# All batches transposed by TensorE, and the row butterfly of batch 1 given back to VectorE

## The chip, the cores and the metric

The kernel runs on one core of one Trainium2 chip. Its time is the device time of one execution in microseconds (us), as the median of several runs. Everything is fp32.

## The reference

The input x is (8, 64, 256, 256): batch, channel, rows, columns. Two layers are added onto it, each behind a group norm (`_gn`: mean and variance over groups of 2 channels and all pixels):

```python
x = x + _L0_conv_ref(_gn(x), w_LL, b_LL, w_LH, b_LH, w_HL, b_HL, w_HH, b_HH)
x = x + _L1_conv_ref(_gn(x), weights1, weights2)
```

Layer 0 is a Haar transform along W and H, one 64x64 channel mix for each of the four bands, and the inverse. Layer 1 is a cosine transform over both axes, of which only 2 x 32 rows and 32 columns of modes are kept, each with its own 64x64 channel matrix, and the cosine transform back:

```python
x_dct = _dct1_2d(x)
low = jnp.einsum('bixy,ioxy->boxy', x_dct[:, :, :m1, :m2], weights1)
high = jnp.einsum('bixy,ioxy->boxy', x_dct[:, :, -m1:, :m2], weights2)
...
return _dct1_2d(out_full)
```

Both layers are linear but for the norms, and the norm of the second layer follows from second moments of the input. So one pass over x can collect the moments (a Gram matrix of the channels) and the low modes.

## The kernel before

It has three stages, one after the other on the same memory.

**Stage one** (to about 611 us, with a tail to about 655 us) reads x once, as `xt`, in 128 steps of 1 MB: 8 batches of 16 chunks (`STEPS = B * CHUNKS`), numbered n = 16 b + k. Two chunks are a pair, d = n // 2, 8 pairs to a batch. **Stage two** multiplies the modes by the spectral weights. **Stage three** reads x again, mixes it, adds the inverse transform and stores.

In stage one, with the columns on the partitions:

- **SyncE** (`load`, L328) loads each chunk into one of four raw buffers, once the pair before last has left it.
- **VectorE** (`butterfly(d)`) forms sums and differences. A full pair takes two steps of two instructions each on 128x2048 elements: the row butterfly into `t` (L576), after which the raw buffer is free (`raw_read`), and the channel-side one from `t` into `hat` (L583). A pair listed in `PLAIN` (`{0: (1, 3, 5), 1: (1, 4)}`: pair numbers within a batch) takes one step only (L570), straight from the raw buffer into `hat`; the missing butterfly is made good by TensorE. `hat` holds two pairs: the step that writes it waits until TensorE is through with the pair before last (`aw_done`, 2 d - 2).
- **TensorE** takes for each chunk its Gram matrix (`gram`, L740, 64 matmul records) and the transform along W (`along_w`, L764, 8 records), which goes to the bank `ps_aw`. For a plain chunk it needs 96 records in place of 64 (`gram_plain`, L710 to L716, summed in `ps_both` and folded in by `merge`), and 16 in place of 8 (L756).
- **ScalarE** (`take_w`) copies `ps_aw` out. In batches 1 to 7 it copies into `a[b % 2]` (L1011).

Each batch's transform along H then runs in `rounds`, woven into the chunks of the next batch: 16 turns (`turn`, L781, four 128x128 transpositions on TensorE each, copied out by ScalarE, L1022), 8 waves (`along_h`, L793) and 2 mixes (L804). Two rounds go with each of the chunks k = 0 to 11, one with each of k = 14 and 15. The last batch has its rounds after the chunks, shared by ScalarE and VectorE.

**Batch 0 has no turns** (`BY_MEMORY = (0,)`). ScalarE copies its `ps_aw` into one of four staging places (L1004), issues a DMA of it to the scratch tensor `a_scr` in memory (L1006), 256 KB for each of the 16 chunks, and SyncE loads it back transposed in 16 DMAs (`load_turned`, L342), two behind each load of a chunk k = 8 to 15 of batch 1. Its waves and mixes run in k = 7 to 15 of batch 1.

The small steps on moments (L484 to L543) run on VectorE between butterflies, at fixed chunks; POOL computes two powers for each batch. The order of each engine's work is written out by hand, and semaphores alone tie the engines.

Of the kernel before, what the change touches and what calls it, by code (L numbers as in the profile page):

```python
# [6 lines left out]
F32 = mybir.dt.float32  # L7
# [4 lines left out]
P = 128  # L12
B, C, H, W = 8, 64, 256, 256
MODES = 32
HP, WP = H // 2, W // 2
K2 = 2 * MODES
CHUNK = 8
# [12 lines left out]
ROUNDS = TURNS + WAVES + MIXES  # L30
STAGES = 4
BY_MEMORY = (0,)
PITCH = HP * C + 1024
PLAIN = {0: (1, 3, 5), 1: (1, 4)}
PLAIN_BATCHES = sorted(PLAIN)
# [63 lines left out]
def build(nc, xt, x, mix_t, biases, weights, constants, out):  # L99
    spec_scr = nc.dram_tensor("spec_scr", (QUADS, 2, C, B, 4 * MODES), F32, kind="Internal").ap()  # L100
    a_scr = nc.dram_tensor("a_scr", (len(BY_MEMORY), P, PITCH), F32, kind="Internal").ap()
    f_scr = nc.dram_tensor("f_scr", (MODES, 2, B, 2, MODES, MODES), F32, kind="Internal").ap()
    with ExitStack() as ctx:
        def sem(name):
            return ctx.enter_context(nc.semaphore(name))
# [80 lines left out]
        plain2 = [hat2[i][:, :, :, :].rearrange("p (r s) j c -> p r s j c", s=2) for i in range(2)]  # L186
        staged = [wlh3[:, 2 * i:2 * i + 2, :, :].rearrange("p b s m -> p (b s m)") for i in range(STAGES)]
        hat = [hat2[i // 2][:, i % 2 * 16:i % 2 * 16 + 16].rearrange("p (r s) i c -> p r s i c", s=2)
# [21 lines left out]
        both_read = sem("both_read")  # L210
        a_stored = [sem(f"a_stored{i}") for i in range(STAGES)]
        a_in = [sem(f"a_in{w}") for w in range(WAVES)]
        aw_done = sem("aw_done")
# [44 lines left out]

        def first_round(b):
            return TURNS if b in BY_MEMORY else 0  # L260

        def rounds_before(b):
            return sum(ROUNDS - first_round(i) for i in range(b))

        def rounds_done(b, q):
            return rounds_before(b) + q + 1 - first_round(b)
# [5 lines left out]
        def staged_before(n):  # L272
            return sum(m // CHUNKS in BY_MEMORY for m in range(n))

# [38 lines left out]

        def a_rows(b, w, i):
            at = C * (w // 4) + MODES * i + w % 4 * 8
            return (a[b % 2][:, at:at + 8, :],
                    a_scr[BY_MEMORY.index(b), at:at + 8, 0:HP * C].rearrange("m (r c) -> r m c", c=C))

        block = ctx.enter_context(nc.Block())

        @block.sync
        def _(sp):
# [11 lines left out]

            def load_turned(b, w):
                if w == 0:
                    for i in range(STAGES):
                        sp.wait_ge(a_stored[i], 16 * (CHUNKS // STAGES) * (BY_MEMORY.index(b) + 1))
                    if b >= 2:
                        sp.wait_ge(x_done, rounds_done(b - 2, TURNS + WAVES - 1))  # L340
                for i in range(2):
                    sp.dma_start(*a_rows(b, w, i)).then_inc(a_in[w], 16)  # L342

            def spectral_weights(slot):
# [8 lines left out]
            for n in range(STEPS):  # L353
                b, k = divmod(n, CHUNKS)
                if k == 8 and b >= 2:
                    store_spectrum(b - 2)
                load(n)
                if k >= 8 and b - 1 in BY_MEMORY:
                    load_turned(b - 1, k - 8)
            sp.wait_ge(x_done, rounds_done(B - 2, TURNS + WAVES - 1))  # L360
# [112 lines left out]
        def _(dve):  # L473
# [149 lines left out]
            gram_moments(B - 1)  # L623
            for i in range(STAGES):
                dve.wait_ge(a_stored[i], 16 * (CHUNKS // STAGES) * len(BY_MEMORY))
            for q in range(1, ROUNDS, 2):
# [72 lines left out]
        def _(pe):  # L699
# [69 lines left out]
            def taken(b, count):  # L769
                if b < B - 1:  # L770
                    pe.wait_ge(x_read, rounds_before(b) + count - first_round(b))
# [12 lines left out]
            def along_h(b, w):  # L784
                if b in BY_MEMORY:
                    pe.wait_ge(a_in[w], 32 * (BY_MEMORY.index(b) + 1))
                elif w == 0:
                    taken(b, TURNS)
                s = w // 4
                for col in range(8):  # L790
                    kw = w % 4 * 8 + col
                    for i in range(2):
                        ins = pe.matmul(round_bank(b, TURNS + w)[C * i:C * i + C, col * K2:(col + 1) * K2],  # L793
                                        a[b % 2][:, C * s + MODES * i + kw, :], tab("dh")[:, i * K2:(i + 1) * K2],
                                        start=True, stop=True)
                return ins
# [12 lines left out]
            def round_(b, q):  # L809
                if b == B - 1 and q >= 4:  # L810
                    taken(b, q - 3)
                elif b == B - 1 and q >= 2:
                    pe.wait_ge(aw_read, STEPS)
                elif q >= first_round(b) + 2:
                    taken(b, q - 1)
                elif b > 0:
                    taken(b - 1, ROUNDS - 1 + q - first_round(b))
# [37 lines left out]
            for n in range(STEPS):  # L855
                b, k = divmod(n, CHUNKS)
                if b > 0 and k == 3:
                    moments(b - 1)
                if b > 0 and k == 7:
                    quadratic(b - 1)  # L860
                if b > 0 and k == 9:
                    energies(b - 1)
                if b > 0 and k == 11:
                    moments1(b - 1)
                gram(n)
                if k == 13 and b in PLAIN:
# [6 lines left out]
                if b > 0 and not by_memory and k in (14, 15):  # L873
                    round_(b - 1, 24 + k - 14)
                along_w(n)
                if by_memory and k == 15:
                    round_(b - 1, ROUNDS - 1)
                if b > 0 and not by_memory and k < 12:
                    round_(b - 1, 2 * k + 1)
# [109 lines left out]
        def _(act):  # L989
# [60 lines left out]
            for n in range(STEPS):  # L1050
# [3 lines left out]
                if b in PLAIN and k == 2 * PLAIN[b][-1] + 2:  # L1054
                    copy_both(b)
                by_memory = b - 1 in BY_MEMORY
                if by_memory and k >= 7:
                    take_round(b - 1, TURNS + k - 7)
                if b > 0 and not by_memory and k < 12:
                    take_round(b - 1, 2 * k)  # L1060
                if b > 0 and not by_memory and k in (14, 15):
                    take_round(b - 1, 24 + k - 14)
                take_w(n)
                if by_memory and k == 15:
                    take_round(b - 1, ROUNDS - 1)
                if b > 0 and not by_memory and k < 12:
                    take_round(b - 1, 2 * k + 1)
# [99 lines left out]
```

## Time and profile before

| | |
|---|---|
| median of 3 runs | 1424.18 us (1421.71 to 1425.61) |
| profiled execution | 1427.4 us, span 1425.4 us, mean granted clock 0.973 |
| TensorE busy | 1317.9 us (92%) |
| VectorE busy | 1142.8 us (80%) |
| ScalarE busy | 471.9 us (33%) |
| DMA moved | 464.45 MB, mean 326 GB/s |
| of it `a_scr` | 16 stores and 16 loads of 256 KB |

The span is the time from the first to the last instruction of one profiled execution. A busy share says little here, as the stages have different limits: each stage is to be read by itself. In the rows below, a line such as `DVE L576 ... x2 [2.78 <-DMA lh<-xt]` is two instructions of VectorE from line 576, before which the engine was idle for 2.78 us until a DMA into `lh` landed. PE is TensorE's matmul side, PEld its weight load, DVE VectorE, ACT ScalarE, SPq the DMA queue of SyncE. `lh` is the large region that holds raw buffers, `hat` and `a` alike. Times in windows and timelines count from the span's start.

### The profile page before, as it was taken

How to read it: one execution, taken by the hardware profiler on the slowest of the kernel's cores; microseconds unless marked ns; L12 is line 12 of the kernel's file. 1: busy time of each engine (PE TensorE's matmuls, PEld its weight loads, DVE VectorE, ACT ScalarE, POOL GpSimd, SP SyncE). 2: the span in 40 equal slices, each digit the busy share in tenths (PEclk: the TensorE clock that was granted, in tenths of full speed). 3: DMA queues.
4: the chain of work that ended last, by engine and by line, in shares of the span. 5: the costliest groups of instructions: out<-in, count | busy, mean ns of one | idle time of the engine just before them, and what ended most of it. 6: DMA issues, size and time to landing. Idle time of an engine off the chain costs nothing.

```text
span 1425.4 us, 47360 instructions
## 1 busy us (share of the span) xinstructions
PE 1317.9 (92%) x21610; PEld 1014.9 (71%) x21610; DVE 1142.8 (80%) x1435; ACT 471.9 (33%) x812; POOL 345.4 (24%) x156
## 2 busy tenths in 40 slices
PE   4989999999999999987458999999999999999997
PEld 3667776767677676766356778878777787877776
DVE  6898999999999999954115877877787787778787
ACT  0112454535353534441102333333333333333322
POOL 0000000000000000010013444444444444444443
PEclk9999999999999999998777999999999999999999
DMA  7889756656665656497978999999999999999997
GB/s 294 330 310 298 272 208 249 233 205 232 237 225 210 251 224 221 179 380 270 363 289 292 425 395 425 409 411 418 406 424 396 423 417 408 409 405 388 394 411 296
DMA packets 90202, 464.45 MB, mean 326 GB/s; under 512 B 24804, under 2 KB 32100, under 8 KB 38932
## 3 DMA queue, kind: packets, MB, share of 16 engines
q1 hardware_dynamic: 64804, 314.69, 58.2%
q10 hardware_dynamic: 25200, 146.75, 25.4%
q8 instruction: 169, 2.77, 0.8%
q14 instruction: 29, 0.24, 0.0%
HBM read 314.94 MB, written 146.28 MB: 324 GB/s over the span
## 4 chain that ended last, share of the span: by engine, by line
PE 53%; DVE 37%; DMA 5%; issue 3%; SPq 0%; POOL 0%; ACT 0%; DVEq 0%; POOLq 0%
PE ps_o L940 33%; DVE t L576 17%; DVE lh L583 16%; PE ps_o L957 10%; PE ps_h L927 4%; DMA lh<-weights 3%; DMA lh<-xt 2%; PE ps_f L907 1%; PE ps_gram L740 1%; DVE lh L570 1%; PE ps_aw L756 1%; PE ps_x L804 1%; PE ps_aw L764 0%; DMA xr<-x 0%; PE ps_x L793 0%
## 5 line engine op out<-in xcount | busy, mean ns | idle before, releaser
L673 DVE SCALAR_TENSOR_TENSOR ot<-ps_o,bias,hi 128x256 f32<-128x256 f32 (+1 forms) x768 | 380.9, 565 | 139.5 <-ACT hi L1101 139.5
L940 PE MATMUL ps_o<-lohi,wlh 128*128 128x256 f32 x2048 | 478.8, 386 | 5.6 <-issue 2.8
L940 PEld LDWEIGHTS ps_o<-lohi,wlh 128*128 128x128 f32 x2048 | 379.4, 190 | 88.6 <-issue 38.1
L469 POOL TENSOR_TENSOR lohi<-xr 128x1024 f32<-128x1024 f32 x128 | 304.1, 2376 | 451.5 <-DVE lohi L663 451.5
L1101 ACT ACTIVATE hi<-ps_o,bias 128x256 f32<-128x256 f32 (+1 forms) x384 | 181.8, 545 | 437.8 <-PE ps_o L957 437.8
L740 PEld LDWEIGHTS ps_gram<-lh 128*64 128x64 f32 x7552 | 235.2, 139 | 81.6 <-issue 50.6
L740 PE MATMUL ps_gram<-lh 128*64 128x65 f32 x7552 | 251.8, 224 | 37.4 <-DVE lh L583 32.6
L576 DVE TENSOR_TENSOR t<-lh 128x2048 f32<-128x2048 f32 x118 | 264.8, 2285 | 17.0 <-DMA lh<-xt 14.9
L583 DVE TENSOR_TENSOR lh<-t 128x2048 f32<-128x2048 f32 x118 | 265.4, 2291 | 6.1
L439 POOL TENSOR_TENSOR rstd<-var,table 128x1 f32<-128x1 f32 x16 | 35.0, 2190 | 594.8 <-DVE var L494 594.8
L663 DVE TENSOR_TENSOR lohi<-xr 128x1024 f32<-128x1024 f32 x128 | 155.5, 1215 | 10.2 <-DMA xr<-x 10.2
L957 PE MATMUL ps_o<-kept,gw 32*128 32x256 f32 x2048 | 148.4, 402 | 0.8 <-DVE gw L691 0.8
L1022 ACT ACTIVATE lh<-ps_x 128x512 f32<-128x512 f32 x100 | 110.6, 1106 | 101.3 <-PE ps_x L781 95.2
L764 PE MATMUL ps_aw<-lh,table 128*32 128x512 f32 x944 | 128.4, 611 | 0.0
L957 PEld LDWEIGHTS ps_o<-kept,gw 32*128 32x128 f32 x2048 | 93.4, 185 | 46.3 <-issue 42.4
L781 PEld LDWEIGHTS ps_x<-table,lh 128*128 128x128 f32 x416 | 68.8, 247 | 45.8 <-issue 40.8
L1011 ACT ACTIVATE lh<-ps_aw 128x512 f32<-128x512 f32 x112 | 68.6, 613 | 71.7 <-PE ps_aw L764 60.3
L781 PE MATMUL ps_x<-table,lh 128*128 128x128 f32 x416 | 87.7, 335 | 0.8 <-ACT lh L1011 0.8
L793 PEld LDWEIGHTS ps_x<-table,lh 128*64 128x64 f32 x1920 | 63.5, 140 | 24.1 <-ACT hs L1022 20.4
L907 PE MATMUL ps_f<-lh,sq 128*32 128x128 f32 x1024 | 42.8, 344 | 39.6 <-DMA sq<-spec_scr 31.1
L793 PE MATMUL ps_x<-table,lh 128*64 128x64 f32 x1920 | 70.1, 225 | 3.1 <-issue 2.4
L907 PEld LDWEIGHTS ps_f<-lh,sq 128*32 128x32 f32 x1024 | 41.0, 154 | 42.0 <-issue 38.6
(93 smaller groups left out, 632.4 us busy)
## 6 DMA issues: line engine op xcount, KB each, us to landing
lh<-xt SPq DMA_DIRECT2D x128, 1024.0 KB, 6.9
xr<-x SPq DMA_DIRECT2D x128, 1024.0 KB, 9.9
out<-ot ACTq DMA_DIRECT2D x127, 1024.0 KB, 12.1
lh<-weights SPq DMA_DIRECT2D x16, 2048.0 KB, 19.0
a_scr<-wlh ACTq DMA_DIRECT2D x16, 256.0 KB, 6.5
lh<-a_scr SPq DMA_DIRECT2D x16, 256.0 KB, 6.7
f_scr<-fo ACTq DMA_DIRECT2D x15, 256.0 KB, 14.9
spec_scr<-spec SPq DMA_DIRECT2D x7, 512.0 KB, 5.2
```

The lines of the kernel that those rows point to most:

```text
L469: pool.tensor_tensor(lohi[n % LOHI][:, 1, :, :], v[:, :, 0, :], v[:, :, 1, :], ALU.subtract).then_inc(hi_ready, 1)
L576: ins = dve.tensor_tensor(t[:, :, s, :, :].rearrange("p r j c -> p r (j c)"), x[:, :, 0, :], x[:, :, 1, :], op)
L583: ins = dve.tensor_tensor(z[:, :, i, 0:C], t[:, :, :, 0, :].rearrange("p r s c -> p (r s) c"), t[:, :, :, 1, :].rearrange("p r s c -> p (r ...
L663: dve.tensor_tensor(lohi[n % LOHI][:, 0, :, :], v[:, :, 0, :], v[:, :, 1, :], ALU.add).then_inc(lo_ready, 1)
L673: ins = dve.scalar_tensor_tensor(ot[n % OUT][:, r, j, :], ps_o[p % PAIRS][:, at, 0, :], bias3[:, 0, b:b + 1], hi[p % 2][:, at, :], ALU.add ...
L740: ins = pe.matmul(ps_gram[b % 2][C * i:C * i + C, s * (C + 1):(s + 1) * (C + 1)], z[:, r, s, i, 0:C], z[:, r, s, i, :], start=k == 0 and r ...
L764: ins = pe.matmul(ps_aw[n % 2][MODES * q:MODES * q + MODES, :], tab("dw")[:, s * MODES:(s + 1) * MODES], z[:, :, s, i, 0:C], start=True, s ...
L781: ins = pe.transpose(round_bank(b, q)[:, c * P:(c + 1) * P], a[b % 2][:, :, 4 * q + c], tab("ident"))
L793: ins = pe.matmul(round_bank(b, TURNS + w)[C * i:C * i + C, col * K2:(col + 1) * K2], a[b % 2][:, C * s + MODES * i + kw, :], tab("dh")[:, ...
L940: ins = pe.matmul(ps_o[p % PAIRS][:, 2 * bank:2 * bank + 2, s, :], wlh3[:, b, s, :], lohi[n % LOHI][:, s, 4 * h + 2 * bank:4 * h + 2 * ban ...
L957: ins = pe.matmul(ps_o[(2 * n + q // 2) % PAIRS][:, q % 2 * 2 + rr, :, :], gw[b % 2][rows, 2 * k + rr, :, :].rearrange("p j c -> p (j c)") ...
L1101: act.activation(hi[p % 2][:, at, :], ps_o[p % PAIRS][:, at, 1, :], ACT.Identity, bias=bias3[:, 1, b:b + 1]).then_inc(hi_out, 1)
```

## The change

No batch goes through memory: the scratch tensor `a_scr`, the staging places, their semaphores, and the DMAs either way are gone. Batch 0 is treated like the others: ScalarE copies into `a[0]` and batch 0 has 16 turns, whose rounds go with chunks 0 to 11, 14 and 15 of batch 1. `PLAIN` keeps the three pairs of batch 0 and loses the two of batch 1, which get VectorE's row butterfly. VectorE no longer waits for the stores before the last batch's rounds. `rounds_before` and the waits built on it count 26 rounds for each batch. The core of the diff:

```diff
-STAGES = 4
-BY_MEMORY = (0,)
-PITCH = HP * C + 1024
-PLAIN = {0: (1, 3, 5), 1: (1, 4)}
+PLAIN = {0: (1, 3, 5)}
...
-    a_scr = nc.dram_tensor("a_scr", (len(BY_MEMORY), P, PITCH), F32, kind="Internal").ap()
...
         def rounds_before(b):
-            return sum(ROUNDS - first_round(i) for i in range(b))
+            return b * ROUNDS
...
-                if k >= 8 and b - 1 in BY_MEMORY:
-                    load_turned(b - 1, k - 8)
...
-            for i in range(STAGES):
-                dve.wait_ge(a_stored[i], 16 * (CHUNKS // STAGES) * len(BY_MEMORY))
...
             def along_h(b, w):
-                if b in BY_MEMORY:
-                    pe.wait_ge(a_in[w], 32 * (BY_MEMORY.index(b) + 1))
-                elif w == 0:
+                if w == 0:
                     taken(b, TURNS)
...
-                by_memory = b - 1 in BY_MEMORY
-                if by_memory and k >= 7:
-                    round_(b - 1, TURNS + k - 7)
-                if b > 0 and not by_memory and k < 12:
+                if b > 0 and k < 12:
                     round_(b - 1, 2 * k)
...
-                if b in BY_MEMORY:
-                    if staged_before(n) >= STAGES:
-                        act.wait_ge(a_stored[n % STAGES], 16 * (staged_before(n) // STAGES))
-                    act.activation(staged[n % STAGES], ps_aw[n % 2][:, :], ACT.Copy).then_inc(aw_read, 1)
-                    act.wait_ge(aw_read, n + 1)
-                    act.dma_start(a_scr[BY_MEMORY.index(b), :, CHUNK * C * k:CHUNK * C * (k + 1)], staged[n % STAGES])\
-                       .then_inc(a_stored[n % STAGES], 16)
-                else:
-                    if k == 0 and b >= 2:
-                        act.wait_ge(x_done, rounds_done(b - 2, TURNS + WAVES - 1))
-                    act.activation(a[b % 2][:, CHUNK * k:CHUNK * k + CHUNK, :].rearrange("p r c -> p (r c)"),
-                                   ps_aw[n % 2][:, :], ACT.Copy).then_inc(aw_read, 1)
+                if k == 0 and b >= 2:
+                    act.wait_ge(x_done, rounds_done(b - 2, TURNS + WAVES - 1))
+                act.activation(a[b % 2][:, CHUNK * k:CHUNK * k + CHUNK, :].rearrange("p r c -> p (r c)"),
+                               ps_aw[n % 2][:, :], ACT.Copy).then_inc(aw_read, 1)
```

## Rows read from the trace of the kernel before

**Rows 1.** Page, part 4: the chain that ended last, by line.

```profile
PE ps_o L940 33%; DVE t L576 17%; DVE lh L583 16%; PE ps_o L957 10%; PE ps_h L927 4%; DMA lh<-weights 3%; DMA lh<-xt 2%; PE ps_f L907 1%; PE ps_gram L740 1%; DVE lh L570 1%; PE ps_aw L756 1%; PE ps_x L804 1%; PE ps_aw L764 0%; DMA xr<-x 0%; PE ps_x L793 0%
```

**Rows 2.** Windows: us; busy (count) of PE, PEld, DVE, ACT, POOL; PEclk; DMA share; GB/s.

```profile
77.93:150.00 72.07, 66.79 (x1558) 49.34 (x1558) 66.29 (x54) 14.52 (x32) 3.13 (x2) 0.98 1.00 311
150.00:226.83 76.83, 75.80 (x1546) 55.63 (x1538) 75.36 (x60) 35.22 (x48) 5.13 (x2) 1.00 0.61 228
...
534.17:611.00 76.83, 73.90 (x1513) 54.25 (x1510) 75.36 (x59) 34.21 (x46) 5.46 (x3) 1.00 0.58 216
...
800.00:1425.00 625.00, 615.33 (x7166) 486.62 (x7164) 491.44 (x840) 199.01 (x413) 280.38 (x118) 1.00 0.99 403
```

**Rows 3.** Timeline, VectorE, batch 1: start, length, what, [idle before, releaser].

```profile
77.93 4.50 DVE L576 TENSOR_TENSOR t<-lh 128x2048 f32<-128x2048 f32 x2
...
87.22 4.50 DVE L570 TENSOR_TENSOR lh<-lh 128x2048 f32<-128x2048 f32 x2 [0.20 <-DVE lh L583]
...
111.44 4.49 DVE L570 TENSOR_TENSOR lh<-lh 128x2048 f32<-128x2048 f32 x2
...
118.97 4.50 DVE L576 TENSOR_TENSOR t<-lh 128x2048 f32<-128x2048 f32 x2 [2.78 <-DMA lh<-xt]
...
129.53 4.50 DVE L576 TENSOR_TENSOR t<-lh 128x2048 f32<-128x2048 f32 x2 [0.41 <-issue]
...
140.46 4.49 DVE L576 TENSOR_TENSOR t<-lh 128x2048 f32<-128x2048 f32 x2 [1.31 <-DMA lh<-xt]
...
150.00 4.49 DVE L576 TENSOR_TENSOR t<-lh 128x2048 f32<-128x2048 f32 x2
```

**Rows 4.** Waits of VectorE, whole span: total, times, longest.

```profile
DVE t L576 <- DMA lh<-xt: 14.9, 3, 10.8
...
DVE lh L570 <- PE ps_aw L756: 5.1, 2, 3.1
```

**Rows 5.** Timeline, SyncE's DMA queue, batch 1: issues.

```profile
113.00 2.15 SPq L342 DMA_DIRECT2D lh<-a_scr  x2
115.96 2.68 SPq L328 DMA_DIRECT2D lh<-xt  x1
```

**Rows 6.** Timeline, VectorE, batch 2.

```profile
168.23 0.32 DVE L543 TENSOR_TENSOR spec<-spec,dcv 64x1 f32<-64x1 f32 x2
...
173.76 4.49 DVE L583 TENSOR_TENSOR lh<-t 128x2048 f32<-128x2048 f32 x2
...
221.88 4.49 DVE L583 TENSOR_TENSOR lh<-t 128x2048 f32<-128x2048 f32 x2
...
226.83 4.50 DVE L576 TENSOR_TENSOR t<-lh 128x2048 f32<-128x2048 f32 x2
```

**Rows 7.** Timeline, TensorE, batch 2 and the start of batch 3.

```profile
161.52 2.04 PE L740 MATMUL ps_gram<-lh 128*64 128x65 f32 x64
163.49 0.85 PE L781 MATMUL ps_x<-table,lh 128*128 128x128 f32 x4
...
168.87 1.08 PE L764 MATMUL ps_aw<-lh,table 128*32 128x512 f32 x8
...
218.66 1.08 PE L764 MATMUL ps_aw<-lh,table 128*32 128x512 f32 x8
...
236.35 2.09 PE L740 MATMUL ps_gram<-lh 128*64 128x65 f32 x64
```

**Rows 8.** Timeline, TensorE, batch 0: last matmuls of two neighbouring plain chunks.

```profile
63.63 1.95 PE L756 MATMUL ps_aw<-lh,table 128*32 128x512 f32 x16
...
68.46 1.95 PE L756 MATMUL ps_aw<-lh,table 128*32 128x512 f32 x16
```

**Rows 9.** Timeline, TensorE: the first matmuls of batch 0 and of batch 1.

```profile
20.00 3.73 PE L740 MATMUL ps_gram<-lh 128*64 128x65 f32 x64 [20.00 <-DVE lh L583]
...
87.08 3.35 PE L740 MATMUL ps_gram<-lh 128*64 128x65 f32 x64 [3.11 <-DVE lh L583]
```

**Rows 10.** Groups by form in batch 2: ScalarE's copy of a turned bank.

```profile
L1022 ACT ACTIVATE lh<-ps_x 128x512 f32<-128x512 f32 x16 | 17.7, 1109 | 14.7 <-PE ps_x L781 13.6
```

More of the change, by code:

```diff
@@ L186, in build @@
         plain2 = [hat2[i][:, :, :, :].rearrange("p (r s) j c -> p r s j c", s=2) for i in range(2)]
-        staged = [wlh3[:, 2 * i:2 * i + 2, :, :].rearrange("p b s m -> p (b s m)") for i in range(STAGES)]
         hat = [hat2[i // 2][:, i % 2 * 16:i % 2 * 16 + 16].rearrange("p (r s) i c -> p r s i c", s=2)
@@ L210, in build @@
         both_read = sem("both_read")
-        a_stored = [sem(f"a_stored{i}") for i in range(STAGES)]
-        a_in = [sem(f"a_in{w}") for w in range(WAVES)]
         aw_done = sem("aw_done")
@@ L257, in build @@
         stored = [sem(f"stored{i}") for i in range(OUT)]
-        def first_round(b):
-            return TURNS if b in BY_MEMORY else 0
         def rounds_before(b):
-            return sum(ROUNDS - first_round(i) for i in range(b))
+            return b * ROUNDS
         def rounds_done(b, q):
-            return rounds_before(b) + q + 1 - first_round(b)
+            return rounds_before(b) + q + 1
         def is_plain(pair):
@@ L270, in is_plain @@
             return d in PLAIN.get(b, ())
-        def staged_before(n):
-            return sum(m // CHUNKS in BY_MEMORY for m in range(n))
         def full_pairs(count):
@@ L312, in modes @@
                     round_bank(b, q)[:, :].rearrange("p (l q g) -> p l q g", q=QUADS, g=4))
[L314 to L317, printed above, removed]
         block = ctx.enter_context(nc.Block())
@@ L333, in store_spectrum @@
                              spec[b % 2][:, :, :, :, :].rearrange("p q a g l -> p q (a g l)")).then_inc(spec_stored, 16)
-            def load_turned(b, w):
-                if w == 0:
-                    for i in range(STAGES):
[L338 to L342, printed above, removed]
             def spectral_weights(slot):
@@ L623, in _ @@
             gram_moments(B - 1)
-            for i in range(STAGES):
-                dve.wait_ge(a_stored[i], 16 * (CHUNKS // STAGES) * len(BY_MEMORY))
             for q in range(1, ROUNDS, 2):
@@ L770, in taken @@
                 if b < B - 1:
-                    pe.wait_ge(x_read, rounds_before(b) + count - first_round(b))
+                    pe.wait_ge(x_read, rounds_before(b) + count)
                 else:
@@ L813, in round_ @@
                     pe.wait_ge(aw_read, STEPS)
-                elif q >= first_round(b) + 2:
+                elif q >= 2:
                     taken(b, q - 1)
                 elif b > 0:
-                    taken(b - 1, ROUNDS - 1 + q - first_round(b))
+                    taken(b - 1, ROUNDS - 1 + q)
                 if q < TURNS:
@@ L867, in _ @@
                     merge(b)
-                by_memory = b - 1 in BY_MEMORY
-                if by_memory and k >= 7:
-                    round_(b - 1, TURNS + k - 7)
-                if b > 0 and not by_memory and k < 12:
+                if b > 0 and k < 12:
                     round_(b - 1, 2 * k)
-                if b > 0 and not by_memory and k in (14, 15):
+                if b > 0 and k in (14, 15):
                     round_(b - 1, 24 + k - 14)
                 along_w(n)
-                if by_memory and k == 15:
-                    round_(b - 1, ROUNDS - 1)
-                if b > 0 and not by_memory and k < 12:
+                if b > 0 and k < 12:
                     round_(b - 1, 2 * k + 1)
@@ L1055, in _ @@
                     copy_both(b)
[L1056 to L1059, printed above, removed]
+                if b > 0 and k < 12:
                     take_round(b - 1, 2 * k)
-                if b > 0 and not by_memory and k in (14, 15):
+                if b > 0 and k in (14, 15):
                     take_round(b - 1, 24 + k - 14)
                 take_w(n)
-                if by_memory and k == 15:
-                    take_round(b - 1, ROUNDS - 1)
-                if b > 0 and not by_memory and k < 12:
+                if b > 0 and k < 12:
                     take_round(b - 1, 2 * k + 1)
```

## The prediction

> **What bounds the kernel now.** I read the chain of work that ended last first. Its shares by line are those of three stages: DVE t L576 and DVE lh L583 make up a third of the span [rows 1], and these are VectorE's two butterfly steps of the first stage, which ends near 611 us; TensorE's lines (L940, L957) carry the last stage. The change touches only the first stage, so the question is who sets its pace. In the windows cut at the start of a batch's first butterfly, batch 2 and batch 7 take 76.83 us each with VectorE busy for 75.36 us of it; batch 1, the one with two plain pairs, takes 72.07 us, with VectorE busy for 66.29 us [rows 2]. The waits of VectorE over the whole span confirm it from the other side: the butterflies wait for nothing but three loads of xt (14.9 us, 10.8 of them at the start of the program) and, twice, for TensorE before a plain pair (5.1 us) [rows 4]. Both of the latter lie in batch 0. From batch 2 on VectorE runs one butterfly after another. So stage one costs what VectorE's instructions cost, and TensorE follows closely: from the first gram of batch 2 (161.52) to the first of batch 3 (236.35) it takes 74.83 us for a period of 76.83 us [rows 7].
>
> **What the change does, part by part.**
>
> *VectorE in batch 1.* Pairs 1 and 4 of batch 1 (starts 87.22 and 111.44) become full. A plain pair is one step of two instructions, 4.50 us [rows 3]; a full pair is two such steps: pair 0 of batch 1 starts at 77.93, and the next at 87.22, 9.29 us later [rows 3]. Two more steps of 4.50 us with a gap of about 0.1 us each make +9.2 us of VectorE time, and nothing covers it, since VectorE is the engine on the path.
>
> *The loads of xt in batch 1.* VectorE waited there for xt for 2.78 and 1.31 us, and the restarts show 0.41 us more [rows 3], 4.50 us together. Two causes go at once. First, a plain pair gives the loads only half the time. Second, the memory route: the DMA share of batch 1 is 1.00 where batch 2 has 0.61 [rows 2], and the SyncE queue puts loads from a_scr between those of xt: the load that pair 5 waited for was issued at 115.96, behind two a_scr loads whose issue began at 113.00 and took 2.15 us [rows 5]. With both causes gone batch 1 has the traffic of batch 2, where no butterfly waits. So -4.5 us (bounds: 0, if they stay, and -4.5).
>
> *The sum, by another way.* After the change batch 1 is, instruction for instruction, what batch 2 is, but for one small step: constant_terms, which exists from batch 2 on and takes 168.23 to about 168.58, 0.35 us with its gap [rows 6]. Batch 2 runs from 150.00 [rows 3] to 226.83 [rows 6]. So batch 1 should take 76.83 - 0.35 = 76.48 us in place of 72.07 us: **+4.4 us**. Part by part gave 9.2 - 4.5 = +4.7; the two differ because a restart after a wait also loses the overlap with the small instruction before it. I take 4.4, as it is read from the very schedule that batch 1 gets.
>
> *TensorE in batch 1.* It gains 16 turns, each four transpositions in 0.85 us [rows 7], +13.6 us at most. It loses the surplus of four plain chunks: a plain chunk takes 68.46 - 63.63 = 4.83 us [rows 8], a full one a gram of about 2.0 us and a transform along W of about 1.0 us [rows 7], so 4 x 1.8 = -7.2 us. That is +6.4 us of work for 4.4 us more time, on an engine that waited 3.11 us at the start of batch 1 [rows 9]. The cover is batch 2's: VectorE's second step of a pair waits until TensorE is through with the pair two before it. In batch 2, the third pair's step starts at 173.76 and the chunk it needs ended at 168.87 + 1.08 = 169.95, 3.8 us early; the tightest place is 221.88 against 218.66 + 1.08 = 219.74, 2.1 us early [rows 6, 7]. Batch 2 had entered with a backlog (its first gram at 161.52 [rows 7], where its butterfly, started at 150.00, was ready at about 159.1). Batch 1 enters with none: there TensorE stood waiting and began at 87.08 [rows 9]. So the margin in batch 1 is these figures plus 2.4 us, and the new turns cost nothing as long as they are covered.
>
> A page of the Trainium skill speaks against this. First the rows: in batch 2, with its 64 transpositions, the granted clock is 1.00, and so it is in batch 7 [rows 2]. "TensorE: Matmul & The Clock Gate", Part 4 on PE-mode transpose, says that transpose mode does not count as busy for the gate in the way that other work does, so that batch 1 might fall to the lower of the two levels (1.2 GHz) with the turns added. By the rows this adds nothing; what it would add if it held is the fourth rival.
>
> *ScalarE in batches 0 and 1.* It copies straight into the transform's rows, which removes 16 DMA issues from its queue, and takes over 16 copies of turned banks at 1109 ns, 17.7 us [rows 10]. Batch 2 shows it 35.22 us busy of 76.83 us [rows 2], and it waits there for TensorE, 13.6 us before those very copies [rows 10]. Cost 0. If it were late, TensorE would be, and then the margin above is the bound.
>
> *Batch 0, SyncE, the last batch.* In batch 0 the two waits for TensorE (5.1 us [rows 4]) come from TensorE's own plain work, and the three plain pairs stay; fewer transfers don't shorten them. Cost 0. SyncE loses 16 issues, and VectorE the wait for stores that had landed hundreds of us before. The loads after batch 1 keep their conditions, so all later stages are moved by the same amount and nothing absorbs it: none of their waits is tied to a time.
>
> **The number.** The profiled execution took 1427.4 us around a span of 1425.4 us, 3.2 us above the median of 1424.18. +4.4 on the span gives 1429.8 us, 1431.8 us for such an execution, and **1428.6 us** for the median.
>
> **Rivals.**
>
> 1. *The 4.5 us of waits are smaller when nothing is profiled.* [...] Then the change has less to give back: up to 9.2 - 0.3 = +8.9 us, 1433.1 us. The same time comes out if the waits stay after the change. Against it: nothing shows where the 3.2 us lie.
>
> 2. *TensorE starts batch 1 at the lower clock and becomes the bound.* After waiting it took 3.35 us for its first gram [rows 9], where 2.04 is usual [rows 7], and at the start of the program 3.73 us [rows 9], 1.8 times as long. If a whole first pair (about 9.2 us with four turns) ran so, it would lose 7.4 us against a margin of 2.1 + 2.4 = 4.5 us: +2.9 us on top of 4.4, 1431.5 us. Against it: the 3.35 us already hold the recovery, 1.3 us in all.
>
> 3. *Faster: the memory route costs more than its profile shows.* Place: VectorE's waits for xt in batch 1. If in ordinary runs they are longer than the 4.5 us seen, their removal pays for the added steps. From 4.5 + 4.4 = 8.9 us on the change is a gain; at three times what is seen (13.5 us) it gives -4.6 us, 1419.6 us. For it: DMA share 1.00 there [rows 2]. Against: only three restarts in eight pairs, and medians below the profiled time.
>
> 4. *The turns drop the clock.* If from the first turn to the last (about 36 us in batch 2) all ran 1.8 times as long, TensorE would take some 28 us more, with a margin of 4.5 us: +24 us, 1452 us. Against it: the same turns at a clock of 1.00 in batches 2 and 7 [rows 2]. It is the case that the page of the Trainium skill named above would make.
>
> 5. *Nothing arrives at the end.* The last stage runs its DMA at a share of 0.99 [rows 2]; its own scatter of a few us could swallow 4.4 us, or a scratch tensor less in memory could place the others better by half a per cent: 1424 to 1426 us.
>
> **Chances.** The forecast 0.70, rival 1 0.11, rival 2 0.06, rival 3 0.04, rival 4 0.01, rival 5 0.08. The likeliest case's own range is 1427 to 1430.5. The range goes down to 1425.5, half of rival 5, and up to 1433.2 for rivals 1 and 2. 0.3% of 1424.18 is 4.3 us, about what a measurement of this kernel can tell from no change, and the forecast of 4.4 sits on that edge: just over half of its 0.70 falls above, 0.38. With rivals 1, 2 and 4 "slower" gets 0.55; the rest of the forecast with rival 5 and part of rival 3 gives "same" 0.42; "faster" 0.03.
>
> **What would show it.** In the profile after: batch 1's window 76.5 us, with VectorE busy about 75 us, DMA share about 0.6 and clock 1.00 (rival 4: below); no wait of a butterfly for xt but the first; the lines L570 with three pairs instead of five and L576 with 61 instead of 59; no wait of L583 for TensorE (rival 2: one or more in batch 1); the batches after it at 76.83, only 4.4 us later; and the last stage as long as before (rival 5: shorter). The prediction is wrong if batch 1 takes other than 76 to 77 us, or if a later window changes by more than one microsecond.

## The result and the profile after

The changed kernel takes 1443.68 us (median of 4 runs, 1439.94 to 1444.41), the kernel before 1424.89 us in the same comparison: ratio 1.0136, 95% interval 1.0104 to 1.0167. It is slower by 19 us, where 4.4 us were forecast and 1433.2 us was the top of the range. The profiled execution took 1443.13 us, span 1441.2 us, 15.8 us more than the span before.

Stage one did nearly what was forecast. Windows of the changed kernel, batch 1 and batch 2 (same columns as [rows 2]):

```profile
76.95:153.83 76.88, 72.24 (x1502) 55.07 (x1504) 75.04 (x57) 32.23 (x44) 5.15 (x2) 0.98 0.60 222
153.83:230.69 76.86, 74.72 (x1513) 54.30 (x1510) 75.38 (x59) 34.23 (x46) 5.14 (x2) 1.00 0.62 229
```

Batch 1 takes 76.88 us (forecast 76.48, 72.07 before [rows 2]); DMA share 0.60, clock 0.98 as before the change. Waits of VectorE, whole span of the changed kernel; they answer to [rows 4]:

```profile
DVE t L547 <- DMA lh<-xt: 10.5, 1, 10.5
DVE lh L541 <- PE ps_aw L725: 4.4, 2, 2.4
...
DVE lh L554 <- DVE t L547: 1.0, 2, 0.5
```

The waits for xt in batch 1 are gone, all that is left of that line is the start. No butterfly of batch 1 waits for TensorE: the 4.4 us are batch 0's. New are two idles of 0.5 us between VectorE's own two steps: one in batch 1 (before 91.19 us), which is about the 0.4 us beyond the forecast, and one before 350.91 us, in a later batch. What causes them is not shown. The clock of batch 1 stayed at 0.98, where 1.00 was forecast.

So the time is lost elsewhere. Four marks of VectorE's timeline cut the span: the last butterfly, the bias step that ends stage one's tail, the last copy of the first waves (from there on the last stage runs steadily), and the last combination. Kernel before:

```profile
606.06 4.49 DVE L583 TENSOR_TENSOR lh<-t 128x2048 f32<-128x2048 f32 x2
...
654.43 0.20 DVE L645 TENSOR_SCALAR bias<-ps_gram,bconst 128x8 f32<-128x8 f32 x1
...
758.29 0.69 DVE L691 COPY gw<-ps_h 128x512 f32<-128x512 f32 x1 [3.31 <-PE ps_h L927]
...
1418.79 2.97 DVE L673 SCALAR_TENSOR_TENSOR ot<-ps_o,bias,hi 128x256 f32<-128x256 f32 x6 [1.75 <-ACT hi L1101]
```

Changed kernel:

```profile
610.34 4.50 DVE L554 TENSOR_TENSOR lh<-t 128x2048 f32<-128x2048 f32 x2
...
655.39 0.19 DVE L614 TENSOR_SCALAR bias<-ps_gram,bconst 128x8 f32<-128x8 f32 x1
...
752.59 0.69 DVE L660 COPY gw<-ps_h 128x512 f32<-128x512 f32 x1 [2.85 <-PE ps_h L889]
...
1434.61 2.98 DVE L642 SCALAR_TENSOR_TENSOR ot<-ps_o,bias,hi 128x256 f32<-128x256 f32 x6 [1.75 <-ACT hi L1050]
```

| | before | after | difference |
|---|---|---|---|
| start to end of last butterfly | 610.5 | 614.8 | +4.3 |
| to the bias step | 43.9 | 40.6 | -3.3 |
| to the last copy of the first waves | 103.9 | 97.2 | -6.7 |
| to the last combination | 663.5 | 685.0 | **+21.5** |

(Differences of the starts above, with the last instruction's length added at the first mark and the last.) The whole loss lies in the last stage, whose code the change doesn't touch. Two windows of 50 us in it, kernel before:

```profile
900.00:950.00 50.00, 50.00 (x693) 39.92 (x694) 38.38 (x66) 17.09 (x36) 23.84 (x10) 1.00 1.01 404
...
1200.00:1250.00 50.00, 50.00 (x572) 39.56 (x571) 39.58 (x67) 15.51 (x33) 21.90 (x10) 1.00 1.01 414
```

Changed kernel:

```profile
900.00:950.00 50.00, 49.76 (x566) 39.36 (x568) 37.88 (x65) 14.96 (x31) 21.38 (x9) 1.00 1.00 404
...
1200.00:1250.00 50.00, 46.44 (x540) 36.88 (x544) 33.95 (x57) 14.62 (x30) 21.36 (x9) 1.00 0.98 384
```

At 900 us the two are close (the counts of matmuls, 693 and 566, differ by one run of 128 short ones that falls into one window and not into the other). At 1200 us TensorE is busy for 46.44 us in place of 50.00, VectorE has done 57 instructions in place of 67, and the DMA rate has gone from 414 to 384 GB/s. What TensorE waits for there, in its timeline, changed kernel:

```profile
1048.10 0.81 PE L902 MATMUL ps_o<-lohi,wlh 128*128 128x256 f32 x3 [0.18 <-issue]
...
1069.07 1.24 PE L902 MATMUL ps_o<-lohi,wlh 128*128 128x256 f32 x5 [0.52 <-issue]
...
1090.28 1.67 PE L902 MATMUL ps_o<-lohi,wlh 128*128 128x256 f32 x7 [0.74 <-issue]
...
1196.30 1.84 PE L889 MATMUL ps_h<-kept,f 64*32 64x64 f32 x126
1201.17 0.32 PE L889 MATMUL ps_h<-kept,f 64*32 64x64 f32 x2 [3.04 <-issue]
...
1291.39 0.41 PE L889 MATMUL ps_h<-kept,f 64*32 64x64 f32 x11 [3.34 <-issue]
```

Kernel before, where the same begins only at 1279.97 us:

```profile
1212.32 1.88 PE L927 MATMUL ps_h<-kept,f 64*32 64x64 f32 x128
...
1279.97 0.81 PE L940 MATMUL ps_o<-lohi,wlh 128*128 128x256 f32 x3 [0.31 <-issue]
...
1301.20 1.24 PE L940 MATMUL ps_o<-lohi,wlh 128*128 128x256 f32 x5 [0.79 <-issue]
...
1322.02 1.67 PE L940 MATMUL ps_o<-lohi,wlh 128*128 128x256 f32 x7 [0.38 <-issue]
...
1343.86 1.46 PE L940 MATMUL ps_o<-lohi,wlh 128*128 128x256 f32 x6 [1.36 <-issue]
```

`<-issue` is idle time in which the engine waited for nothing that the profile shows. The stalls come once in a group of four chunks (21 to 24 us apart), and from one to the next the place moves back by two matmul records: with 3, 5, 7 left of a run of 16, later within L889, the wave of the inverse transform along H (a run of 64 matmuls, 128 records, 1.88 us when nothing stalls: the first line of the kernel before above). The changed kernel meets at 1048.10 us what the kernel before meets at 1279.97 us, eleven groups later, and it goes through worse places after that: 3.0 us at 1201.17, 3.3 us at 1291.39.

A place that moves steadily through the loop and asks for no semaphore is a place in the instruction stream. I counted it: the matmul records before a stall, from the windows that end there, and from the kernel's program the instructions that belong to them (in records of the trace, an fp32 matmul is two weight loads and two matmuls, a transposition one of each, and each instruction that only waits is one more; I call these slots).

```
kernel        stall at   matmuls before   slot    slot mod 256
before        1279.97    20343            40898   194
before        1343.86    21105            42434   194
after         1048.10    17427            35010   194
after         1201.17    19204            38595   195
after         1291.39    20219            40643   195
after         1337.21    20727            41667   195
```

All 18 such stalls of both kernels from 945 us on lie at 194 to 197 mod 256. The profile's line on DMA queues (the same in both kernels) has the same figure in another form:

```profile
q8 instruction: 169, 2.77, 0.8%
```

169 packets of instructions with 2.77 MB are 16.4 KB each: 256 slots of 64 bytes. The Trainium skill, "Advanced Engine Details and Errata", section ISA Cache, gives cache lines of 16 KB, 256 instructions; the trace agrees. So every 256 slots TensorE needs a new block, and these blocks travel on DMA engines that the last stage keeps at a share of 1.0. A block that holds nothing but the short matmuls of a wave is used up in 1.9 us; one of ordinary chunks of the last stage lasts some 19 us (21.2 us from the stall at 1279.97 to that at 1301.20, less the wave).

The trace also has these packets one by one. While TensorE stood still before 1201.17 us (from 1198.14 on), one of them came; this is the DMA view of the changed kernel from 1198 to 1201 us:

```profile
q8 instruction: 1, 0.02, 2.2%
```

It began at 1198.78 us, took 1.05 us, and TensorE went on 1.34 us after its end. It is the same at every stall on issue of both kernels from 945 us on: a packet of 16384 bytes had ended 1.2 to 1.5 us before TensorE went on. What differs between the stages is when the next such packet begins. Over all the kernels of this document, it began 1.1 us (median) after the end of a stall in batches 2 to 7, where the DMA share is about 0.6, and 3.8 us (median) after one in the last stage, at a share of 1.0; in batch 1 of the kernel before, also at a share of 1.00, 2.1 to 3.1 us. The packets themselves take 1.0 us in both stages. So blocks come later where the DMA engines are full. Stage one has such stalls too, 6 to 8 of at most 1.2 us in batches 2 to 7 of the two kernels, but there VectorE sets the pace and they cost nothing.

The change takes 206 slots out of TensorE's stream ahead of the last stage (43462 to 43256 in all: 40 matmul records fewer for each of the four chunks that stop being plain, 4 for their merge, 64 more for the transpositions, each with its weight load, and 6 waits). 206 fewer is 50 more mod 256. A group of four chunks is 512 slots and 4 to 5 more, so that the borders move back by that much in each; 50 over 4.5 are the eleven groups.

### The profile page after: what moved, and what is told of

Same layout as the page of the kernel before. It is cut to its first block, busy times and chain, and to the rows that moved or that the text cites. A ratio compares the mean times of both kernels' runs of the same rounds, so it can differ in the third digit from the quotient of the medians.

```text
span 1441.2 us, 47119 instructions
## 1 busy us (share of the span) xinstructions
PE 1323.2 (92%) x21510; PEld 1017.1 (71%) x21510; DVE 1151.6 (80%) x1439; ACT 487.8 (34%) x822; POOL 347.2 (24%) x156
## 3 DMA queue, kind: packets, MB, share of 16 engines
q8 instruction: 169, 2.77, 0.8%
## 4 chain that ended last, share of the span: by engine, by line
PE 52%; DVE 39%; DMA 4%; issue 4%; POOL 0%; ACT 0%; DVEq 0%; SPq 0%; POOLq 0%
PE ps_o L902 33%; DVE t L547 18%; DVE lh L554 18%; PE ps_o L919 10%; PE ps_h L889 4%; DMA lh<-weights 3%; PE ps_f L869 1%; PE ps_gram L709 1%; DMA lh<-xt 1%; PE ps_x L771 1%; PE ps_aw L725 1%; PE ps_aw L733 0%; DVE ot L642 0%; DMA xr<-x 0%; DVE lh L529 0%
## 5 line engine op out<-in xcount | busy, mean ns | idle before, releaser
L902 PE MATMUL ps_o<-lohi,wlh 128*128 128x256 f32 x2048 | 482.3, 388 | 10.3 <-issue 5.7
L709 PEld LDWEIGHTS ps_gram<-lh 128*64 128x64 f32 x7808 | 242.9, 139 | 80.5 <-issue 42.2
L709 PE MATMUL ps_gram<-lh 128*64 128x65 f32 x7808 | 259.8, 225 | 40.2 <-DVE lh L554 37.7
L547 DVE TENSOR_TENSOR t<-lh 128x2048 f32<-128x2048 f32 x122 | 273.8, 2285 | 12.3 <-DMA lh<-xt 10.5
L554 DVE TENSOR_TENSOR lh<-t 128x2048 f32<-128x2048 f32 x122 | 274.4, 2292 | 7.1 <-DVE t L547 1.0
L976 ACT ACTIVATE lh<-ps_x 128x512 f32<-128x512 f32 x116 | 128.2, 1106 | 123.2 <-PE ps_x L750 117.0
L965 ACT ACTIVATE lh<-ps_aw 128x512 f32<-128x512 f32 x128 | 78.4, 612 | 114.5 <-PE ps_aw L733 89.1
L750 PEld LDWEIGHTS ps_x<-table,lh 128*128 128x128 f32 x480 | 79.3, 248 | 53.2 <-issue 47.6
L750 PE MATMUL ps_x<-table,lh 128*128 128x128 f32 x480 | 101.4, 335 | 0.8 <-ACT lh L965 0.8
L889 PE MATMUL ps_h<-kept,f 64*32 64x64 f32 x4096 | 64.0, 262 | 15.6 <-issue 13.8
L889 PEld LDWEIGHTS ps_h<-kept,f 64*32 64x32 f32 x4096 | 57.9, 178 | 27.5 <-issue 25.4
```

What stands on the lines that cost most here:

```text
L547: ins = dve.tensor_tensor(t[:, :, s, :, :].rearrange("p r j c -> p r (j c)"), x[:, :, 0, :], x[:, :, 1, :], op)
L554: ins = dve.tensor_tensor(z[:, :, i, 0:C], t[:, :, :, 0, :].rearrange("p r s c -> p (r s) c"), t[:, :, :, 1, :].rearrange("p r s c -> p (r ...
L709: ins = pe.matmul(ps_gram[b % 2][C * i:C * i + C, s * (C + 1):(s + 1) * (C + 1)], z[:, r, s, i, 0:C], z[:, r, s, i, :], start=k == 0 and r ...
L750: ins = pe.transpose(round_bank(b, q)[:, c * P:(c + 1) * P], a[b % 2][:, :, 4 * q + c], tab("ident"))
L889: ins = pe.matmul(ps_h[p][MODES * q:MODES * q + MODES, c * K2:(c + 1) * K2], f[b % 2][rows, :, 8 * w + c], tab("ch")[rows, q * K2:(q + 1) ...
L902: ins = pe.matmul(ps_o[p % PAIRS][:, 2 * bank:2 * bank + 2, s, :], wlh3[:, b, s, :], lohi[n % LOHI][:, s, 4 * h + 2 * bank:4 * h + 2 * ban ...
```

## The experiments

The theory to test, **A**: what the change costs beyond stage one is where the borders of 256 slots fall in the last stage. Rivals: **B**, without `a_scr` other tensors lie elsewhere in memory and the last stage's DMA is slower; **C**, the work that TensorE gained. The stages' lengths are read as above, each from the one profiled execution of its kernel. That execution can lie off the median: by +12.8 us in before_pad12, +11.0 in before_s50, -5.3 in after_s206. So a length of the last stage is good to some 10 us, and the medians have to bear it out. First four kernels, two that only move the stream and two that make half of the change.

### after_pad52

```diff
+            for _ in range(52):
+                pe.matmul(ps_tiny[:, 256:258], tab("ident"), tab("ident")[:, 0:2], start=True, stop=True)
             for n in range(STEPS):
```

> The changed kernel with 52 small matmuls (2 columns, into an unused place) at the start, while TensorE waits for its first data: 208 more instruction slots, which brings TensorE's instruction stream back to within 2 slots (mod 256) of where it stood in the kernel before; the change as such had taken 206 slots out. Theory A (fetch phase: TensorE's instructions come in blocks of 256, and the last stage stalls where a block's border follows its densest matmuls): the last stage shrinks by some 15 us or more, and the time is 1424.9 + 4.3 for stage one = about 1429 us. Theory B (memory placement without the scratch tensor slows the last stage's DMA): nothing changes, 1443 us. Theory C (TensorE's added work): 1443 us.

Measured: 1450.5 us, ratio 1.0174 (1.0118 to 1.0229). The expected total was missed by 21 us, and the profile says why. TensorE's timeline, and under it VectorE's:

```profile
17.12 22.32 PE L823 MATMUL ps_tiny<-table 128*128 128x2 f32 x104 [17.12 <-DMA mt<-mix_t]
39.37 3.74 PE L709 MATMUL ps_gram<-lh 128*64 128x65 f32 x64
```

```profile
47.60 4.49 DVE L554 TENSOR_TENSOR lh<-t 128x2048 f32<-128x2048 f32 x2 [16.50 <-PE ps_aw L733]
```

The padding isn't free: it ran for 22 us into the first gram, and the end of the last butterfly moved from 614.8 to 634.0 us, +19.2 us. The last stage took 669.7 us in place of 685.0, the first stalls of its regular part came at 1196 us, and the large ones not before 1322. So A's claim on the last stage held to 6 us, and the total is no test.

### before_pad12

The same with `range(12)` in the kernel before.

> The kernel before with 12 such small matmuls at the start: 48 more slots, which brings its stream to within 2 slots of the changed kernel's place (206 fewer is 50 more, mod 256). No other edit. Theory A: the last stage's stalls start ten groups earlier and it takes 15 us longer: about 1440 us. Theories B and C: 1425 us.

Measured: 1447.09 us, ratio 1.0178 (1.0117 to 1.0240). The kernel before, with twelve tiny matmuls at its start, is as slow as the changed one. Its last stage is 697.4 us long (663.5 without them), 5 us went in stage one; by the medians, 23 us in all. B and C can't bring this about; A had 7 us too little.

### before_onlyplain

```diff
-PLAIN = {0: (1, 3, 5), 1: (1, 4)}
+PLAIN = {0: (1, 3, 5)}
```

> Half of the change: batch 1 has no plain pairs, batch 0 still goes through memory. VectorE's first stage: +9.2 us of steps, less the waits for xt that the plain pairs alone cause (up to 4.5): +4.7 to +9.2. Theory A: 329 slots fewer, 183 more mod 256; the block's border starts the last stage 73 slots behind where it was in the other half of the loop and ends it before the stretch where stalls were seen, so the last stage is as before or 3 us shorter: 1427 to 1434 us. Theory B: the scratch tensor is there, so +4.7 to +9.2 too, 1430 to 1434 us. Theory C: as B.

Measured: 1426.62 us, ratio 1.0009 (0.9982 to 1.0036), no difference that can be told, and just under A's range. The last butterfly ends at 617.0 us (+6.5 us), the last stage takes 657.0 us (-6.5 us), the two cancel. Waits of VectorE in stage one, and the window of batch 1:

```profile
DVE t L576 <- DMA lh<-xt: 12.1, 3, 10.8
```

```profile
79.21:156.07 76.86, 62.66 (x1418) 45.29 (x1418) 75.03 (x57) 15.12 (x28) 5.14 (x2) 0.96 0.95 290
```

Batch 1 takes 76.86 us here too, as in the changed kernel, though all of `a_scr`'s traffic is there and the DMA share is 0.95. The waits for xt come down to 12.1 us, 10.8 of it the start. The butterflies given back are enough to make nearly all of these waits go; the memory route causes little of them once VectorE is slower.

### after_plain1

```diff
-PLAIN = {0: (1, 3, 5)}
+PLAIN = {0: (1, 3, 5), 1: (1, 4)}
```

> The other half of the change: no batch goes through memory, but pairs 1 and 4 of batch 1 stay plain. TensorE then has 74.8 + 7.2 = 82 us of work in batch 1 against 67.6 us of VectorE, so the plain pairs make TensorE the bound there: stage one is +4 to +8 us. Theory A: 123 slots more than before, so the border starts the last stage near the stretch where stalls begin and stays in it for all 28 groups, some 1.3 us each: last stage +20 to +40 us, 1450 to 1470 us. Theory B: no scratch tensor, as the changed kernel, 1443 to 1447 us.

Measured: 1456.65 us, ratio 1.0224 (1.0166 to 1.0282). Stage one ends at 619.0 us, 4.2 us after the changed kernel's: TensorE is the bound where plain pairs and turns meet. VectorE's waits for xt are gone from batch 1 here as well, though the plain pairs are there:

```profile
DVE t L547 <- DMA lh<-xt: 10.7, 1, 10.7
```

This doesn't single out the memory route as their cause, since VectorE now waits for TensorE in batch 1 (4.1 us at 118.46 us alone), which gives the loads more time too. The last stage takes 691.7 us. Three of TensorE's stalls in it:

```profile
791.40 2.42 PE L902 MATMUL ps_o<-lohi,wlh 128*128 128x256 f32 x10 [2.06 <-issue]
...
879.50 0.43 PE L889 MATMUL ps_h<-kept,f 64*32 64x64 f32 x3 [3.60 <-issue]
...
978.00 0.50 PE L889 MATMUL ps_h<-kept,f 64*32 64x64 f32 x12 [5.34 <-issue]
```

They set in at once and end at 1024 us; the three slots are 194 and 195 mod 256 again. A expected them through all 28 groups; they last for some twelve. The total and the last stage (28 us longer than before) are in A's ranges, above B's.

The four leave the size of stage one's share open, because the padding itself cost time. The next three pad with waits that are already met, which TensorE takes in where it idles for its first data, and the one after them is for B.

### after_s206

```diff
             pe.wait_ge(ones_set, 2)
+            for _ in range(412):
+                pe.wait_ge(ones_set, 2)
             pe.wait_ge(params_in, 16 * 8)
```

(Two waits make one instruction.)

> The changed kernel with 206 instruction slots put in at the start, as waits that are already met, ahead of the first gram, where TensorE idles anyway: its stream ends at the very slot at which that of the kernel before ends, and stage one should lose nothing (in after_pad52 the 52 padding matmuls ran from 17.12 to 39.44 us and delayed stage one by 19 us). Theory A (fetch phase): the last stage as in the kernel before, stage one as in the changed one (+4.4): 1426 to 1431 us. Theory B (placement) and C (TensorE's work): 1443 us.

Measured: 1430.32 us, ratio 1.0058 (1.0035 to 1.0080), over 13 us less than the changed kernel (11 us by the ratios) by an edit that computes nothing. Last stage 664.4 us (685.0 after, 663.5 before). TensorE's timeline:

```profile
23.55 3.74 PE L709 MATMUL ps_gram<-lh 128*64 128x65 f32 x64 [23.55 <-issue]
...
1278.27 0.81 PE L904 MATMUL ps_o<-lohi,wlh 128*128 128x256 f32 x3 [0.60 <-issue]
...
1320.30 1.67 PE L904 MATMUL ps_o<-lohi,wlh 128*128 128x256 f32 x7 [1.20 <-issue]
...
1341.81 2.10 PE L904 MATMUL ps_o<-lohi,wlh 128*128 128x256 f32 x9 [1.05 <-issue]
```

The stalls are back where the kernel before has them: 1278.27, 1320.30, 1341.81 against 1279.97, 1322.02, 1343.86. The first gram starts at 23.55 us in place of 20.00 [rows 9], so that the padding still costs 3.3 us at the end of the last butterfly (618.1); without them it would be 1427, by subtraction.

### after_s133 and before_s183

The same edit with 266 waits in the changed kernel and 366 in the kernel before: both streams then stand 183 slots on from the kernel before, mod 256.

> The changed kernel with 133 slots put in, which gives it the place (183 more than before, mod 256) of before_onlyplain, whose last stage had no fetch stall from its first wave on and took 657.0 us (663.5 before, 685.0 in the changed kernel). Theory A: last stage 657 us, total 1416 to 1424 us, and no fetch stall after the first three waves of it. Theories B and C: 1443 us.

> The kernel before with 183 slots put in: the same place as after_s133 and before_onlyplain. Theory A: last stage 657 us and the total 6 us under the kernel before, 1415 to 1420 us; after_s133 stands 4.4 us above it, which is what the change as such costs. Theories B and C: 1424 us.

Measured: after_s133 1426.57 us, ratio 1.0019 (1.0003 to 1.0036), 10 runs; before_s183 1421.84 us, ratio 0.9994 (0.9978 to 1.0010), 10 runs. Last stages 659.7 and 658.5 us, neither with a stall from 765 us on. The changed kernel is 17 us faster for its padding, though 2.6 us above the range expected. before_s183 came out at 1421.84 where up to 1420 was expected, no gain that can be told. The pair, with the borders at the same places, is what the change costs as such: 1426.57 - 1421.84 = **4.7 us**, of the forecast 4.4; by the two ratios it is 0.25%, 3.6 us, each ratio being uncertain by 0.16% (2.3 us). That agrees with the forecast, and can't tell 4.4 from 2 or 6.

### after_scratch

```diff
+    a_scr = nc.dram_tensor("a_scr", (1, P, HP * C + 1024), F32, kind="Internal").ap()
     f_scr = nc.dram_tensor("f_scr", (MODES, 2, B, 2, MODES, MODES), F32, kind="Internal").ap()
```

> The changed kernel with the scratch tensor a_scr still allocated between the two others, unused, so that the tensors behind it stand where they stood before. Instruction streams are those of the changed kernel. Theory A: 1440 to 1445 us. Theory B: the last stage is as before, 1426 to 1431 us.

Measured: 1444.94 us, ratio 1.0163 (1.0132 to 1.0195); last stage 686.5 us. B falls: the loss stays with the scratch tensor in place, and it went in after_s206 and after_s133 without it. C falls by the same two, which have all the work of the changed kernel.

### after_split and before_split

If a block of short matmuls is the trouble, cutting the run must help though the borders stay:

```diff
                 if k % 4 == 3 and b + 1 < B:
-                    inverse_h(b + 1, k // 4)
+                    inverse_h(b + 1, k // 4, range(4))
                 if n + 1 < STEPS:
                     mix_chunk(n + 1)
+                if k % 4 == 3 and b + 1 < B:
+                    inverse_h(b + 1, k // 4, range(4, 8))
```

> The changed kernel, no padding, its stream where it was (50 more slots than before, mod 256). In the last stage the inverse transform along H, a run of 64 short matmuls or 256 slots, is cut in two halves with the mixing matmuls of a chunk (32 to 64 slots, five times as long each) between them, so that no block of 256 slots is all short matmuls. Theory A (a block of short matmuls is used up before the next one has come): the stalls in the last stage go though the place of the borders stays, last stage 655 to 666 us, total 1420 to 1429 us. Rival A2 (it is the place of the borders alone, or a fixed cost for each fetch): 1440 to 1445 us.

> The same cut in the kernel before. Its last stage had stalls of 2.8 us at four borders from 1279.97 us on, and 7 us longer than with none. Theory A: last stage 655 to 664 us, total 1417 to 1424 us, and after_split 4.4 us above it. Rival A2: 1424 us and as long a last stage as before.

Measured: after_split 1434.96 us, ratio 1.0095 (1.0067 to 1.0123); before_split 1433.87 us, ratio 1.0077 (1.0048 to 1.0105). Against its own form without the cut, the changed kernel gains 9 us by the medians (6 us by the ratios) and has no stall on issue left in the last stage from 760 us on, with the borders where they were; so the place of the borders alone doesn't make the stalls. Both expected totals were missed all the same: 1434.96 lies between the ranges of A and A2, and the kernel before loses 13 us by the cut (1420.88 without it in the same comparison). The cut has a price of its own that I had put at nothing. TensorE's timeline, after_split:

```profile
840.70 1.15 PE L922 MATMUL ps_o<-kept,gw 32*128 32x256 f32 x16 [1.27 <-ACT gw L1046]
...
1182.35 1.15 PE L922 MATMUL ps_o<-kept,gw 32*128 32x256 f32 x16 [1.28 <-ACT gw L1046]
```

The transform along W now comes right behind the second half and waits 1.28 us for ScalarE's copy of it, at seven places, 8.9 us. That doesn't make up all of the last stage's 673.3 and 679.8 us; why before_split's is the longer of the two, with one larger stall (1.6 us), stays open. With the cut in both, the change costs 1.1 us by the medians (0.2% by the ratios, each uncertain by 0.28%), which is no test of the 4.4.

### before_s50 and before_s240

Last, the plainest form of the reversal, and a test of the direction in which borders move: 100 and 480 waits in the kernel before.

> The kernel before with 50 slots put in at the start as waits already met: nothing else changes, and the borders stand where they stand in the changed kernel. Its stage one should be that of before (610.5 us; in before_pad12 the padding matmuls had cost it 5 us). Theory A: last stage 685 us (663.5 before), total 1438 to 1446 us. Any theory that puts the loss on the transpositions, on the pairs or on memory: 1424 us.

> The kernel before with 240 slots put in, which is 16 fewer mod 256. In the kernel before the first stall of the last stage's second half is at its 24th wave, and from wave to wave the borders move by 4 slots; with 16 fewer the first comes four waves later, so that none of the 28 has one. Theory A: last stage 657 to 660 us, total 1417 to 1423 us, like before_s183. Theory A with a wrong direction of the shift: eight stalls in place of four, 1428 to 1432 us.

Measured: before_s50 1442.19 us, ratio 1.0112 (1.0084 to 1.0140), 17.6 us more than before by the medians. In its profiled execution, the slowest of the five at 1453.16 us, the last stage takes 693.0 us, 29.5 us longer than before, and the last butterfly ends at 613.6 us, 3.1 us late. TensorE's timeline:

```profile
1050.60 0.81 PE L942 MATMUL ps_o<-lohi,wlh 128*128 128x256 f32 x3 [0.43 <-issue]
...
1071.55 1.24 PE L942 MATMUL ps_o<-lohi,wlh 128*128 128x256 f32 x5 [0.49 <-issue]
...
1203.02 0.42 PE L929 MATMUL ps_h<-kept,f 64*32 64x64 f32 x2 [3.61 <-issue]
...
1300.25 0.43 PE L929 MATMUL ps_h<-kept,f 64*32 64x64 f32 x11 [4.43 <-issue]
```

These are the changed kernel's stalls (1048.10, 1069.07, 1201.17, 1291.39 us there; 2 to 3 us later here, the last 9), in a kernel that has none of its change. before_s240: 1427.95 us, ratio 1.0030 (1.0013 to 1.0047). Its last stage has no stall from 758 us on and takes 660.5 us, as A said; the total missed, because 240 padding slots delayed the start and the last butterfly ended at 620.9 us, 10.3 us late.

## Why the prediction was wrong, by its own steps

- **The step that failed**: "The loads after batch 1 keep their conditions, so all later stages are moved by the same amount and nothing absorbs it: none of their waits is tied to a time." The semaphores don't contradict it. But the last stage depends on how many instructions TensorE had before it, as a block of 256 slots ends where the count says. A change of the last stage's length was put at 0 and measured +21.5 us; it was undone by padding alone (after_s206: 664.4 us, total 13 us lower; after_s133: 17 us lower) and brought about in the kernel before by padding alone (before_s50: total 17.6 us higher).
- **The middle** was to move as a whole as well; it got shorter by 10.0 us. Fetch stalls are there too (3.74 us at 748.99 us before, 1.86 us at 743.71 us after), but no run isolates this; its length ran from 137 to 148 us over the two kernels and their padded forms.
- **VectorE in batch 1**, +4.4 us: measured 76.88 - 72.07 = +4.8 us in the profiles; at the end of stage one +4.3, where the start came 1 us earlier; +4.7 us between medians of equal borders (3.6 by the ratios). Right within what was measured, and nothing beyond it shows as the cost of the change as such.
- **The waits for xt** went, as taken. How much each of the two causes named had weighed is not separated: in before_onlyplain the memory route stayed and they were all but gone (1.3 us), and in after_plain1 the plain pairs stayed and they were gone too, but there VectorE was held up by TensorE.
- **TensorE's 16 turns at nothing**: right. No butterfly in batch 1 waited for it. The prediction's working had one loose reading, which changed nothing: the 74.83 us between two grams are a distance of starts, not TensorE's work, of which the window has 75.80 us [rows 2]. The granted clock was 0.98 in batch 1, as before without any transposition, and 1.00 in batch 2. By the Trainium skill, "TensorE: Matmul & The Clock Gate", Part 4 on PE-mode transpose, it might have fallen with the turns; this trace doesn't agree.
- **ScalarE and batch 0 at nothing**: right.
- **The rivals.** Rivals 1 to 3 put prices on stage one; with equal borders there was nothing clear of the noise beyond the forecast that would call for one. Rival 5 had looked at the right place, the last stage, with the wrong sign and mechanism (after_scratch). None but rival 4 came as far as 1443 us, and against that one its row spoke already. The sum was made from engines and queues; the instruction stream wasn't among them, though the trace of before held four such stalls of 0.3 to 1.4 us in the last 150 us of the last stage.

## What to carry to other kernels

Where a run of short matmuls stands in a stage that keeps the DMA engines full, a change of the number of TensorE's instructions far ahead of it can move the time by 1% or more, up (before_s50, 1.1%) or down (after_s133 against the changed kernel, 1.2%). Before a gain or a loss is put down to an edit, look at idle time on issue, count its slots mod 256, and compare kernels padded to equal places. Look also at when the packets of instructions end: here the stalls ended 1.2 to 1.5 us behind one. Padding with waits already met is a cheap control if it fits in idle time, and the padding itself has to be timed.

## What the runs showed of the hardware

Stalls on issue lay at one residue, 194 to 197 mod 256 slots, in all kernels where I counted. They ended 1.2 to 1.5 us after a packet of 16384 bytes of instructions had ended (both kernels, from 945 us on), and after a stall the next packet began 3.8 us later in the last stage, 1.1 us later in stage one at a DMA share of 0.6 (medians). In the steady part of the last stage the stalls stood in the wave or in the chunk right behind it, and were up to 5.3 us long (after_plain1, 978.00 us) behind a wave of 1.9 us. The loss exceeds the sum of the stalls: 17.3 us of stalls stand in the changed kernel's timeline from 1048 us on and 2.8 us in that of the kernel before, for a stage 21.5 us longer; the DMA engines, at a share of 1.01 before, fell to 0.98 between 1200 and 1250 us. That transfers lost in a full stage are not made up later would explain it; no run tests that. And an instruction that only holds two waits already met is not free: the first gram started at 20.95 us with 183 of them (before_s183), 23.55 with 206 (after_s206) and 27.32 with 240 (before_s240), which is 0.114 us for each in all three, and at 20.03 us with 50 (before_s50), where they fit into the 20.00 us that TensorE idles in any case.
